# Three small operands of VectorE's long operations move from SBUF into a PSUM bank (two-layer graph network, one core)

**Profile.** One profiled execution on the slowest core, in us unless ns is written; L12 is line 12 of the kernel. 1 busy time (PEld: TensorE's weight loads), 2 busy tenths in 40 slices (PEclk: granted clock), 3 DMA queues, 4 the chain that ended last, 5 costly groups with the idle time before them and its releaser, 6 DMA issues.

```text
span 1551.4 us, 20014 instructions
## 1 busy us (share of the span) xinstructions
PE 1134.8 (73%) x5198; PEld 841.7 (54%) x5198; DVE 1328.8 (86%) x3937; ACT 611.9 (39%) x1423; POOL 1060.9 (68%) x809
## 2 busy tenths in 40 slices
PE   5899998999989989870078777777888777775000
PEld 3677776777777777760045555545555555553000
DVE  6999999999999999960699899999999999983589
ACT  2545445444444454430144444444444444442000
POOL 7655567787887776666468888888888888875000
PEclk9655566555665565555556666666666666667555
DMA  7999986666666666632556666555556555533899
GB/s 237 318 320 311 326 220 152 152 145 158 143 158 137 144 164 140 151 62 11 187 158 168 159 165 151 138 130 125 129 137 138 137 137 133 135 70 57 328 389 391
DMA packets 155542, 271.86 MB, mean 175 GB/s; under 512 B 73947, under 2 KB 90540, under 8 KB 154533
## 3 DMA queue, kind: packets, MB, share of 16 engines
q1 hardware_dynamic: 79380, 226.68, 43.8%
q0 software_dynamic: 68992, 24.64, 18.4%
q10 hardware_dynamic: 7056, 19.27, 3.1%
HBM read 195.91 MB, written 114.13 MB: 200 GB/s over the span
## 4 chain that ended last, share of the span: by engine, by line
POOL 25%; PE 25%; DVE 20%; DMA 14%; issue 12%; ACT 3%; SPq 1%; POOLq 0%; ACTq 0%; DVEq 0%
PE ps_s L551 12%; POOL agg L500 10%; POOL agg L464 9%; POOL t L491 5%; DMA agg<-sums,once 3%; PE ps_k L625 2%; DMA agg<-u,once 2%; PE ps_s L589 2%; DVE ynrm L1014 2%; DVE ygam L1016 2%; PE ps_q L581 2%; DMA kept_in<-x_mid 2%; PE ps_k L538 2%; DVE t L807 2%; PE ps_k L539 2%
## 5 line engine op out<-in xcount | busy, mean ns | idle before, releaser
L551 PEld LDWEIGHTS ps_s<-msg,same 128*128 128x128 f32 x1960 | 386.3, 303 | 31.2 <-issue 29.1
L551 PE MATMUL ps_s<-msg,same 128*128 128x49 f32 (+1 forms) x1960 | 391.1, 382 | 3.0 <-DVE msg L918 2.0
L500 POOL DMA_INDIRECT agg<-sums,once x196 | 325.4, 1660 | 77.6 <-issue 57.6
L491 POOL DMA_INDIRECT t<-agg,src_all x196 | 217.6, 1110 | 81.6 <-issue 51.2
L422 POOL DMA_INDIRECT nodes<-in_table,dst_all x196 | 195.7, 999 | 103.4 <-issue 50.1
L625 PE MATMUL ps_k<-h_t,rw_sb 56*128 56x256 f32 x588 | 118.9, 519 | 138.1 <-ACT hid L717 136.4
L625 PEld LDWEIGHTS ps_k<-h_t,rw_sb 56*128 56x128 f32 x588 | 62.5, 241 | 176.5 <-ACT hid L717 157.0
L638 PE MATMUL ps_m<-hid,rw_sb 128*64 128x256 f32 x588 | 135.4, 631 | 0.0
L538 PE MATMUL ps_k<-types_lo,low_hot 128*128 128x392 bf16 x196 | 95.5, 487 | 45.3 <-DVE low_hot L801 44.2
L807 DVE SCALAR_TENSOR_TENSOR t<-iota_hi,hi_all,ps_k 128x392 f32<-128x392 f32 x196 | 113.7, 616 | 1.8 <-PE ps_k L539 1.8
L530 PEld LDWEIGHTS ps_k<-centre,xt 96*128 96x128 f32 x392 | 70.3, 269 | 61.7 <-issue 61.7
(11 more groups left out here) (150 smaller groups left out, 2521.5 us busy)
## 6 DMA issues: line engine op xcount, KB each, us to landing
agg<-in_both SPq DMA_DIRECT2D x14, 2758.0 KB, 13.3
t<-agg SPq DMA_DIRECT2D x49, 784.0 KB, 4.7
kept<-kept_out SPq DMA_DIRECT2D x49, 404.0 KB
kept_in<-kept SPq DMA_DIRECT2D x49, 404.0 KB, 5.4
agg<-bias_rows SPq DMA_DIRECT2D x49, 384.0 KB, 4.3
out<-t ACTq DMA_DIRECT2D x49, 384.0 KB, 5.9
rows<-in_src_rows SPq DMA_DIRECT2D x49, 256.0 KB, 4.1
rows<-in_dst_rows SPq DMA_DIRECT2D x49, 256.0 KB, 3.4
```

Source lines behind the costliest of these rows:

```text
L491: pool.indirect_dma_start(t2[b % T2S][:, t, :], None, wide, bass.IndirectOffsetOnAxis(ap=src_all[:, c:c + 1], axis=0)).then_inc(ends_in[b ...
L500: pool.indirect_dma_start(agg1, bass.IndirectOffsetOnAxis(ap=once1[b % LAG1][:, t:t + 1], axis=0), sums1[b % LAG1][:, t, :], None, compute ...
L551: last = mm(ps_s[:, t * width:(t + 1) * width], kept_same[:, at:at + P], m[:, v, :], start=(v == t), stop=(v == TILES - 1))
```

**Starting point.**

| what | value |
|---|---|
| median of 3 runs | 1557.85 us (1553.53 to 1558.82) |
| profiled execution, time / span | 1553.13 us / 1551.4 us |
| busy in 850 to 1250 us: VectorE / GpSimd / TensorE / ScalarE | 368.6 / 327.9 / 308.4 / 176.2 us of 400 |
| granted TensorE clock, same stretch | 0.64 |
| gathers of stage two on GpSimd (L491), ns | median 980, mean 1110, longest 1899 |
| scatter-adds of stage two on GpSimd (L500), ns | median 1604, mean 1660, longest 2533 |

**Computes.**

```python
# first layer, h = relu(layernorm(x))
agg = segment_sum(msg, src); tot = segment_sum(mj, src)
agg = agg / clip(tot, 1e-08)[:, None]
y = h + agg
x = x + (y - mean(y)) / sqrt(var(y) + 1e-5) * gamma + beta
# second layer, h = relu(layernorm(x))
h1 = relu(einsum('ni,rij->nrj', h, weight1) + bias1)
h2 = einsum('nrj,rjo->nro', h1, weight2)
agg = segment_sum(h2[src, rel_type] * norm, dst)
return x + relu(agg + bias2)
```

**Modification.** Two per-row statistics, `ktot` (the ratio) and `yrstd` (the inverse standard deviation), and a copy of `gamma` are held in the PSUM bank `ps_q` during stage two in place of SBUF. The operations `u`, `ynrm` and `ygam` then read one operand from SBUF and one from PSUM; their outputs and their long inputs stay in SBUF. The transposes of `msg1_t`, which used that bank, write into the second half of the bank `ps_t`, whose first half holds the transposes of `h2`. ScalarE waits for both pairs of transposes before it copies out the first, and TensorE waits for `msg1_done` before it writes the bank anew. One copy brings `gamma` into PSUM when stage one's last use of `ps_q` is over.

```diff
-        ktot = sb("ktot", [P, G])
-        yrstd = sb("yrstd", [P, G])
...
         ps_q = psum("ps_q", [P, 512])
+        ktot, yrstd, gamma_ps = ps_q[:, 0:G], ps_q[:, G:2 * G], ps_q[:, 2 * G:2 * G + H]
...
@@ TensorE, stage two
                 if e < NBLOCK:
+                    need(pe, S["msg1_done"], f)
                     pe.wait_ge(S["rel_done"], e + 1)
...
-                        last = nc.tensor.transpose(ps_q[:, t * P:(t + 1) * P], msg1_t[:, t * P:(t + 1) * P], ident[:, :])
+                        last = nc.tensor.transpose(ps_t[:, BE // 2 + t * P:BE // 2 + (t + 1) * P], msg1_t[:, t * P:(t + 1) * P], ident[:, :])
...
@@ ScalarE, stage two
                 if 0 <= f < NBLOCK:
+                    need(act, S["m1t_done"], g + 1)
                     act.wait_ge(S["h2t_done"], f + 1)
                     need(act, S["k2_done"], f)
                     nc.scalar.copy(h2_t[:, :], ps_t[:, 0:BE // 2]).then_inc(S["h2t_copied"], 1)
...
-                        last = A(msg1[:, t, :], ps_q[:, t * HALF:t * HALF + H], ACT.Copy, scale=norm_all[:, c:c + 1])
+                        last = A(msg1[:, t, :], ps_t[:, BE // 2 + t * HALF:BE // 2 + t * HALF + H], ACT.Copy, scale=norm_all[:, c:c + 1])
...
@@ VectorE, stage two
+            dve.wait_ge(S["logit_done"], NBLOCK)
+            V.tensor_copy(gamma_ps, gamma_b[:, :]).then_inc(S["gamma_done"], 1)
...
-                    V.tensor_tensor(ktot[:, :], rtot[:, :], kin[:, ST:ST + G], ALU.mult).then_inc(S["ktot_done"], 1)
+                    V.tensor_tensor(ktot, rtot[:, :], kin[:, ST:ST + G], ALU.mult).then_inc(S["ktot_done"], 1)
...
-                    V.tensor_tensor(u[:, :, :], on[:, :, AW:AW + H], cols(ktot[:, :], H), ALU.mult).then_inc(S["u_done"], 1)
+                    V.tensor_tensor(u[:, :, :], on[:, :, AW:AW + H], cols(ktot, H), ALU.mult).then_inc(S["u_done"], 1)
...
-                    V.reciprocal(yrstd[:, :], ystd[:, :]).then_inc(S["yrstd_done"], 1)
+                    V.reciprocal(yrstd, ystd[:, :]).then_inc(S["yrstd_done"], 1)
                     dve.wait_ge(S["yrstd_done"], b + 1)
-                    V.tensor_tensor(ynrm[:, :, :], y[:, :, :], cols(yrstd[:, :], H), ALU.mult).then_inc(S["ynrm_done"], 1)
+                    V.tensor_tensor(ynrm[:, :, :], y[:, :, :], cols(yrstd, H), ALU.mult).then_inc(S["ynrm_done"], 1)
                     dve.wait_ge(S["ynrm_done"], b + 1)
-                    V.tensor_tensor(ygam[:, :, :], ynrm[:, :, :], each(gamma_b[:, :], G), ALU.mult).then_inc(S["ygam_done"], 1)
+                    dve.wait_ge(S["gamma_done"], 1)
+                    V.tensor_tensor(ygam[:, :, :], ynrm[:, :, :], each(gamma_ps, G), ALU.mult).then_inc(S["ygam_done"], 1)
```

More of the change, by code:

```diff
@@ L268, in build @@
                  "asum_done ac_done asq_done arl_done avar_done arsum_done astd_done apc_done "
-                 "tot_done rtot_done ktot_done u_done y_done ysq_done yssq_done yvar_done ystd_done yrstd_done ynrm_done "
+                 "gamma_done tot_done rtot_done ktot_done u_done y_done ysq_done yssq_done yvar_done ystd_done yrstd_done ynrm_done "
                  "ygam_done x2_done x2b_done stat_done cen_done sq_done evar_done estd_done erstd_done rel_done "
```

**After the run.** About level: a run takes 0.39% less time than it did.

The changed kernel takes 1553.75 us (median of 20 runs, 1546.28 to 1558.33), the kernel before 1558.14 us (20 runs, 1551.45 to 1567.7). The ratio is 0.9961, with a 95% interval of 0.9944 to 0.9978: 6.1 us by the ratio (0.0039 x 1558), 4.4 us by the medians. The profiled execution has a span of 1550.4 us, that of the kernel before 1551.4 us. These two single executions differ by only 1.0 us because the changed one came to stage two 4.2 us later (first `asum` at 751.6 us against 747.4), before any changed operation had run but the short copy of `gamma`. The kernel before with only a later part of stage two altered began it at 751.7 us, so such a difference arises without the change. What follows therefore compares stage two alone, and the size of the gain is taken from the ratios.

What follows compares the result with a forecast made beforehand. Stage two was taken as bound by a 13.43 us loop, with GpSimd sometimes ahead; about 4 us from 14 blocks and perhaps 1 us near the end gave 1557.9 - 5, written as 1552.5 us, range 1542 to 1561.

Steps and rivals of the forecast that it cites:

- What holds the stage: Stage two: a TensorE, ScalarE, VectorE loop of 13.43 us a block; GpSimd close behind, holding the chain near the start.
- The main cause: Stage two: `u`, `ynrm` and `ygam`, with one input from PSUM, stop holding up GpSimd's gathers and adds; about 5 us.
- GpSimd's saving: Stage two: some 0.45 us a block comes off GpSimd's four gathers and four scatter-adds.
- VectorE's operations keep their length: Stage two: operations with one PSUM input should take as long as before; `glog` took 356 ns, `raw` from SBUF 358.
- The way to the slower side: Stage two: `yrstd` and `ktot` in PSUM add 0.3 us to 49 blocks, 15 us, giving 1567 us; chance of slower 0.14.
- the transposes' move was called hidden: Stage two: `h_t`'s copy waits 0.4 to 0.7 us longer, hidden because `hid` starts over 3 us later; no cost.
- GpSimd's turns: Stage two: 14 blocks at 13.73 us instead of 13.43, about 4 us, and perhaps 1 us near the end.

**Why the prediction was right, and where two of its terms were off.**

**What holds the stage: right.** The prediction had a loop through VectorE, ScalarE and TensorE of 13.43 us a block in stage two, with GpSimd close behind and now and then ahead. After the change 39 of 44 turns (a turn is one block of stage two, from one `asum` to the next) take 13.42 to 13.45 us, before it 22 did. Leaving out one of GpSimd's four scatter-adds, with VectorE's work as it was, took the turns above 13.6 us from seven to none; that shows that those were GpSimd's. Left out of the changed kernel, the same add took nothing off its long turns.

**The main cause: right.** The kernel got 0.39% faster (ratio 0.9961, 0.9944 to 0.9978) because three long operations of VectorE, `u`, `ynrm` and `ygam`, no longer read both inputs from SBUF and so no longer hold up GpSimd's indirect gathers and scatter-adds. With the transposes moved as in the change but the three operands left in SBUF, the kernel took 1.0027 of the time before, the gathers stayed at a mean of 1122 ns and the adds at 1668. In the kernel before, stretches of slow turns look like this (timeline; start, length):

```profile
916.12 1.16 DVE L1014 TENSOR_TENSOR ynrm<-y,yrstd 128x960 f32<-128x960 f32 x1
916.44 1.66 POOL L491 DMA_INDIRECT t<-agg,src_all  x1 [0.31 <-issue]
...
920.88 0.35 DVE L935 TENSOR_REDUCE asum<-t 128x4 f32<-128x192 f32 x1 [0.74 <-DMA t<-agg,src_all]
...
923.40 1.15 DVE L967 TENSOR_TENSOR y<-u,kept_in 128x960 f32<-128x960 f32 x1
923.45 2.52 POOL L500 DMA_INDIRECT agg<-sums,once  x1 [0.30 <-issue]
```

A gather takes 1.66 us beside `ynrm`, where 0.94 us is what it needs alone, an add 2.52 us beside `y`, where 1.54 us is; VectorE then waits 0.74 us for the gathers' data, and the turn takes 14.3 us instead of 13.43. The changed kernel at about the same point of the stage:

```profile
920.31 1.15 DVE L1017 TENSOR_TENSOR ynrm<-y,ps_q 128x960 f32<-128x960 f32 x1
921.50 1.15 DVE L1020 TENSOR_TENSOR ygam<-ynrm,ps_q 128x960 f32<-128x960 f32 x1
921.87 1.58 POOL L499 DMA_INDIRECT agg<-sums,once  x1 [0.30 <-issue]
922.68 1.16 DVE L1024 TENSOR_TENSOR x<-ygam,t 128x960 f32<-128x960 f32 x1
...
924.24 0.35 DVE L938 TENSOR_REDUCE asum<-t 128x4 f32<-128x192 f32 x1
...
925.25 1.15 DVE L957 TENSOR_TENSOR u<-t,ps_q 128x960 f32<-128x960 f32 x1
925.61 1.55 POOL L499 DMA_INDIRECT agg<-sums,once  x1 [0.30 <-issue]
```

The adds beside `ygam` and `u` take 1.58 and 1.55 us, and `asum` waits for nothing. `y` and `x` still read two inputs from SBUF, yet no add of 800 to 1360 us takes above 2 us (before: 10); what `y` still holds is one gather in nearly every turn, which takes 1.17 to 1.33 us.

**GpSimd's saving: right in size.** The prediction had some 0.45 us a block; the means over 800 to 1360 us fell by 74 ns for four gathers and 62 ns for four adds, 0.54 us.

**VectorE's operations keep their length: right.** `ynrm` took 1158 ns with both inputs in SBUF and 1153 ns with one in PSUM. The Trainium skill ("VectorE: DVE Perf Modes", the section on the TRN2 errata) gives an f32 tensor_tensor as (N + 151) / 0.96 ns. For 960 elements that is an estimate of 1157 ns, and the trace agrees. Its table there has 62 cycles more for a source in PSUM than for one in SBUF; this trace does not show them where one of two inputs lies in PSUM, and the measurement decides.

**The way to the slower side: did not come.** Writing the inverse std to PSUM took 278 ns against 270, the ratio 171 against 165, and `ynrm` starts 0.31 to 0.32 us after the start of `yrstd`, before 0.31. The loop is 13.43 us with them as without.

**The step that failed: the transposes' move was called hidden.** The prediction reasoned that ScalarE's copy of `h_t`, 0.4 to 0.7 us later, is hidden because `hid` starts over 3 us after it for another reason, and put the move at nothing. The loop did keep its 13.43 us, and yet the move alone, with the three operands left in SBUF, made the kernel 0.27% slower (ratio 1.0027, 1.0003 to 1.0052). The products with the weights over 800 to 1360 us, in the kernel before and with the move alone:

```profile
L625 PE MATMUL ps_k<-h_t,rw_sb 56*128 56x256 f32 x496 | 99.3, 513 | 122.0 <-ACT hid L717 121.1
```

```profile
L627 PE MATMUL ps_k<-h_t,rw_sb 56*128 56x256 f32 x492 | 110.3, 568 | 111.7 <-ACT hid L720 92.8 <-ACT h_t L703 18.9
```

Something does wait for the copy: TensorE stands idle for 18.9 us, 0.46 us a turn, before its first matmuls with it, where it had run on. The mean of all the products with the weights went from 513 to 568 ns, the granted clock of 800 to 1360 us from 0.64 to 0.59, and turns below 13.35 us from eleven to two. With one of GpSimd's four adds left out of both kernels, the one with the old order of transposes is 2.5 us ahead of the changed one between the first and last turn, in one execution each. That the move costs time is shown, narrowly, by the ratio; that it costs it through the clock is what the rows suggest and no run isolates.

**The net came from two mis-sized terms.** The forecast was 5 us for GpSimd's turns and 0 for the move. Measured by ratios, the operands in PSUM are worth 0.66% (0.9934, some 10 us) and the move costs 0.27% (about 4 us), which leaves 6.1 us. That the net lies so near to the forecast of 5 is in part luck, since the two misses point opposite ways. The 5 us were read from one execution of the kernel before, as the mean length of its blocks over 13.43 us, in which short turns offset long ones: its turns above 13.43 us add up to 6.2 us in excess, and its turns below 13.43 us save 4.0. In the kernel with the move alone the excess adds up to 7.8 us. These are single executions, and the intervals of the ratios leave 0.4 to 1.0% for the operands and 0.03 to 0.5% for the move. The sum itself was written down wrongly by a little: 1557.9 less 5 is 1552.9 us, not 1552.5.

**Which of the three operations matters** is not a matter of sharing out. All of this is with the transposes moved. With `gamma` alone in PSUM the gathers' and adds' means stayed at 1126 and 1664 ns (ratio 1.0006, 0.9982 to 1.0031), with the ratio `ktot` alone the time was 0.9989 (0.9965 to 1.0012) and the adds' mean rose to 1744 ns, with `yrstd` and `gamma` 0.9971 (0.9941 to 1.0) and the adds' mean rose to 1815. Only all three together brought both means down. These three intervals overlap, and the last one overlaps that of the full change (0.9944 to 0.9978), so the order by time stays open.

**What to carry to other kernels.**

Where GpSimd's indirect DMAs run close to the length of a loop, look in the timeline at what VectorE runs when one of them takes longer than its shortest: a small operand of a two-input operation, a per-row factor or a broadcast row, cost nothing to read from PSUM here (1153 ns against 1158) and let GpSimd through. Look at all long operations that GpSimd can meet, since a hold that is taken from one can move to the next. Measure what freeing the bank costs elsewhere by a kernel with that part alone; here it took about 0.27 of 0.66%.

**What the runs showed of the hardware.**

- A VectorE operation with two inputs in SBUF holds a gather or add that starts while it runs until it ends. An add that started 0.05 us into `y` took 2.52 us, one 0.46 us into `u` 2.12 us, against 1.54 us at the shortest; a gather 0.32 us into `ynrm` 1.66 us against 0.94 us. Each excess (0.98, 0.58, 0.72 us) is 0.11 to 0.12 us less than what the VectorE operation still had to run (1.10, 0.69, 0.84 us). In the kernel before this difference is 0.11 to 0.13 us for all 37 gathers of 800 to 1360 us that start beside `ynrm`. With one input of `ynrm` in PSUM 39 such gathers took 0.94 or 0.95 us.
- The Trainium skill ("SBUF — State Buffer", the section on SBUF's two separate sides) calls the port pair that VectorE and GpSimd share an exclusive lock that whoever starts first has for its whole instruction, for a VectorE operation with two SBUF inputs only against a GpSimd one that reads SBUF. The trace agrees for VectorE; the other way round it does not: an add that ran from 921.87 us did not delay `x` at 922.68 us, which took its 1.16 us, and the measurement decides.
- A TensorE that waits 0.46 us once a turn, with the same matmuls to do, was granted 0.59 of its clock instead of 0.64 over 560 us. All six kernels with the new order of transposes had 0.58 or 0.59, the two with the old one 0.63 and 0.64. The runs do not show that the wait is the reason.
